# Attention stack on one core: the front projected once and spread through DRAM, null keys' halves in one product, and waits between GpSimd's pieces

## The chip, the cores and the metric

One core of a Trainium2 chip. TensorE (PE) multiplies, VectorE (DVE) and ScalarE (ACT) work on whole tiles in SBUF and PSUM, GpSimd (POOL) does elementwise work on SBUF, SyncE (SP) issues the DMAs. Each engine runs its instructions in program order and waits on semaphores. The metric is the device time of one launch in microseconds, median of the runs.

## The reference

The input is x, 16 sequences of 512 rows by 128 (float32). Four residual blocks follow each other, each sequence on its own:

- attention A: layer norm, one product to q, k, v (16 heads of 8), scores under a mask (a causal window of 128 keys, and every 64th key), softmax, weights times v, a product with Wproj;
- a feed-forward block: layer norm, a mix with the row before, two products, a sigmoid gate times a product of a squared ReLU;
- attention B: two layer norms, q and k of 16 heads of 64 normalised and scaled, two learned "null" keys and values ahead of the sequence's, a bias by distance, causal softmax, weights times v, a product with Wout;
- the feed-forward block again.

## The kernel before

Products that must be exact to float32 are done in halves: a value is a float16 (the high half) plus a float16 rest (the low half), and `product` (L539 to L544) issues three matmuls: high by high, low by high, high by low.

The work of a sequence is cut into five streams of numbered steps. F is the front: attention A and its feed-forward block (136 steps). P projects q, k and v of attention B (54). Z finds the peaks of the scores, the null keys' scores and, at its end, the output product and the last feed-forward block (58). S computes scores (40, two for each of 20 fills of 1024 columns). V multiplies the weights by v (16, one a head). Three sequences are under way at once. The order in which an engine takes steps is written out by hand: `WEAVE` holds for each engine a string of 304 letters, which is repeated, and `LAG` says how many letters of a stream pass before its first step. One run through the string is one sequence more; it is called a period here.

The front's keys and queries of attention A are kept as `ka4` and `qa4`: four groups of four heads, and in each group 96 rows: for a head, its 8 dimensions three times (high, high, low for keys; high, low, high for queries), so that one matmul sums the three terms. Rows 96 to 128 hold the softmax shift. To get there, the weights are written in the setup already spread out so (`wa4`, L757 to L769), and front steps F6 to F13 run eight products, one for each of keys and queries and group, each of three matmuls of 512 columns. ACT copies the high half (L1318), DVE writes the stacked rows with one instruction (L1537). TensorE and ACT may run two products ahead.

GpSimd then makes `km` (`mask_keys`, L850): for each group and each block of 128 keys, a copy of the keys for each head with the other heads' rows zeroed, in two pieces of two heads. Three blocks at F8 to F11 (24 pieces, then 4 small ones for the every-64th keys), the fourth block later, when a buffer comes free. Front steps F17 to F20 on TensorE are the first four peaks of attention A, and wait each for the masks of one group more. GpSimd's other work is the low halves: `kql` at the 16 fan steps of P (two pieces each, L887) and `pl` at the 20 fills of S (four pieces each, L899). V of a head waits for `pl` of the fills that it reads; ACT's exponential of a fill waits for `pl` of the fill three before.

`b_nulls` (L1166) scores the null keys: for each of two halves of the heads, four row blocks and four pairs, a `product` with the keys' high half `nkh` and low half `nkl` (4 columns each), and a bias matmul a block: 52 matmuls. DVE copies the result (L1625).

SP only loads the next sequence's x (at the front's step AM, which is 125) and stores a finished one (last step of Z).

## Time and profile before

| | |
|---|---|
| median of 3 runs | 2687.88 us (2686.08 to 2690.68) |
| the profiled execution | 2687.76 us, its span 2686.0 us |
| mean granted TensorE clock | 0.971 |
| PE busy | 2507.0 us, 93% |
| DVE, ACT, POOL busy | 1964.2 (73%), 1754.1 (65%), 1471.4 (55%) |
| DMA | 16.42 MB, mean 6 GB/s |

A line of the page's groups is: line, engine, operation, tile written and tiles read, count, then busy us, mean ns of one, and the engine's idle time just before with what ended it. Matmuls are pipelined, and each is shown with its full passage; what one costs the engine is the distance to the next one's start.

### The profile page before, as it was taken

The page shows a single profiled execution, that of the slowest core. Times are in us where ns is not written, and L with a number is a line of the kernel's source. Part 1 is how long each engine was busy: PE and PEld are TensorE (multiplying, and loading weights), DVE is VectorE, ACT ScalarE, POOL GpSimd, SP SyncE. Part 2 cuts the span into 40 slices and gives each one's busy share as a digit, 9 for nine tenths or more (in the row PEclk, how much of TensorE's full clock was granted, in tenths as well). Part 3 has the DMA queues.
Part 4 walks back from the last instruction along what each step waited for, and adds up shares of the span by engine and source line. Part 5 has one row for each costly group of instructions (what it writes and reads, how often), then busy time and mean ns, then how long its engine had stood idle before and what let it go on. Part 6 is the DMA issues. An engine that isn't in the chain of part 4 may idle for free.

```text
span 2686.0 us, 84556 instructions
## 1 busy us (share of the span) xinstructions
PE 2507.0 (93%) x34932; PEld 1626.1 (61%) x34932; DVE 1964.2 (73%) x4280; ACT 1754.1 (65%) x2775; POOL 1471.4 (55%) x2448
## 2 busy tenths in 40 slices
PE   2769999999999999999999999999999999999977
PEld 0335757657575765757566575756657575665746
DVE  6358595977869587695958769596886959688572
ACT  1246757667675766768577676867767686776755
POOL 3024737556473755647375663746566374656455
PEclk9779999999999999999999999999999999999988
DMA  1000000000000000000000000000000000000000
GB/s 43 1 5 2 7 5 6 6 2 6 6 7 5 7 6 2 6 6 7 5 6 2 6 6 6 7 5 7 2 6 6 6 7 5 6 2 6 2 5 6
DMA packets 20567, 16.42 MB, mean 6 GB/s; under 512 B 1856, under 2 KB 19936, under 8 KB 20064
## 3 DMA queue, kind: packets, MB, share of 16 engines
q1 hardware_dynamic: 20192, 11.02, 1.4%
q8 instruction: 284, 4.65, 0.7%
q14 instruction: 91, 0.75, 0.1%
HBM read 6.82 MB, written 4.19 MB: 4 GB/s over the span
## 4 chain that ended last, share of the span: by engine, by line
PE 70%; DVE 14%; POOL 10%; ACT 3%; issue 2%; DVEq 0%
PE scores_b L1192 11%; POOL km L853 8%; PE out_a L1001 5%; PE scores_a L979 4%; PE peaks_a L943 4%; PE scores_a L982 3%; PE peaks_b L1258 3%; PE scores_b L542 3%; PE peaks_a L947 3%; PE peaks_b L1153 3%; PE scores_b L544 2%; PE scores_b L543 2%; DVE scratch L1619 2%; PE out_b L1224 2%; DVE tops L1638 2%
## 5 line engine op out<-in xcount | busy, mean ns | idle before, releaser
L899 POOL TENSOR_TENSOR pl<-scratch,ph 128x256 f16<-128x256 f32 x1280 | 818.6, 671 | 286.6 <-ACT ph L537 285.9
L853 POOL TENSOR_TENSOR km<-front_space,head_rows 96x256 f16<-96x256 f16 x512 | 302.5, 622 | 503.8 <-PE scores_a L982 378.4
L887 POOL TENSOR_TENSOR kql<-scratch,kqh 128x256 f16<-128x256 f32 x512 | 333.0, 684 | 394.2 <-ACT kqh L537 394.2
L1416 ACT ACTIVATE scratch<-scores_b 128x1024 f32<-128x1024 f32 x320 | 326.7, 1021 | 118.4 <-PE scores_b L1202 99.5
L1638 DVE TENSOR_REDUCE tops<-peaks_b 128x2 f32<-128x1024 f32 (+2 forms) x384 | 320.9, 864 | 77.5 <-PE peaks_b L1162 74.2
L1339 ACT ACTIVATE front_space<-scores_a 128x512 f32<-128x512 f32 x448 | 265.2, 592 | 162.9 <-PE scores_a L982 161.5
L1483 DVE TENSOR_REDUCE amin<-peaks_a 128x2 f32<-128x512 f32 (+1 forms) x448 | 307.0, 685 | 63.5 <-PE peaks_a L947 62.1
L537 ACT ACTIVATE ph<-scratch 128x1024 f16<-128x1024 f32 x320 | 338.0, 1056 | 17.2 <-PE out_b L1226 13.8
L1224 PE MATMUL out_b<-vbh,ph 128*128 128x65 f16 x2560 | 285.7, 194 | 0.0
L1226 PE MATMUL out_b<-vbh,pl 128*128 128x65 f16 x2560 | 285.1, 194 | 0.0
L1225 PE MATMUL out_b<-vbl,ph 128*128 128x64 f16 x2560 | 284.7, 193 | 0.0
L1224 PEld LDWEIGHTS out_b<-vbh,ph 128*128 128x128 f16 x2560 | 243.1, 98 | 4.7
L1225 PEld LDWEIGHTS out_b<-vbl,ph 128*128 128x128 f16 x2560 | 240.3, 99 | 0.0
L1226 PEld LDWEIGHTS out_b<-vbh,pl 128*128 128x128 f16 x2560 | 237.7, 97 | 0.0
L1377 ACT ACTIVATE ph<-scores_b 128x512 f32<-128x512 f32 x256 | 152.9, 597 | 129.5 <-PE scores_b L544 120.8
L537 ACT ACTIVATE kqh<-scratch 128x512 f16<-128x512 f32 x256 | 158.8, 625 | 97.8 <-DVE scratch L1619 96.2
L943 PE MATMUL peaks_a<-mask_a,identb 128*128 128x512 bf16 x448 | 177.7, 397 | 24.9 <-POOL km L853 7.8
L1662 DVE RECIPROCAL rden_b<-out_b 128x4 f32<-128x4 f32 x256 | 45.6, 178 | 203.6 <-PE out_b L1226 202.5
L1600 DVE COPY scratch<-scores_b 128x512 f32<-128x512 f32 x256 | 171.5, 683 | 22.8 <-ACT ph L1377 21.7
L1217 PE MATMUL out_b<-nvx,pnx 96*128 96x65 f16 x1024 | 183.2, 197 | 1.2 <-DVE work_space L1665 1.1
L979 PE MATMUL scores_a<-mask_t,identb 128*128 128x512 bf16 x448 | 178.0, 397 | 5.1 <-ACT front_space L1339 4.0
L1001 PE MATMUL out_a<-front_space,va 128*9 128x128 f32 x3584 | 181.1, 281 | 1.1 <-ACT front_space L1339 1.1
(319 smaller groups left out, 6707.4 us busy)
## 6 DMA issues: line engine op xcount, KB each, us to landing
x_in<-in_L_attn_a_x SPq DMA_DIRECT2D x16, 256.0 KB, 2.9
out<-x_b SPq DMA_DIRECT2D x16, 256.0 KB, 2.3
kqh<-in_L_attn_b_Wkv SPq DMA_DIRECT2D x1, 1024.0 KB, 4.8
scratch<-in_L_attn_b_Wq SPq DMA_DIRECT2D x1, 512.0 KB
wout<-in_L_attn_b_Wout SPq DMA_DIRECT2D x1, 512.0 KB
scratch<-in_L_attn_a_Wqkv SPq DMA_DIRECT2D x1, 192.0 KB
nv_sb<-in_L_attn_b_null_kv SPq DMA_DIRECT2D x12, 4.0 KB
wproj<-in_L_attn_a_Wproj SPq DMA_DIRECT2D x1, 64.0 KB
```

The costliest lines, as they stand in the source:

```text
L537: return nc.scalar.activation(o, i, ACT.Copy, **kw)
L853: ins = nc.gpsimd.tensor_tensor(km[0:ROWS, kt % 3, g * GR + j:g * GR + j + 2, :], ka4[0:ROWS, g, kt * P:(kt + 1) * P].unsqueeze(1).broadca ...
L887: ins = nc.gpsimd.tensor_tensor(kql[:, a % 8 // 4, pair_of(a), s], raw[:, a % 8, s], kqh[:, a % 8 // 4, pair_of(a), s], ALU.subtract)
L899: ins = nc.gpsimd.tensor_tensor(pl[:, f % RING, s], pf[:, f % 3, s], ph[:, f % RING, s], ALU.subtract)
L1001: ins = pe.matmul(to(h), va[:, kt, h, :], prob_a[:, t % 3, r * P:(r + 1) * P], start=(g == 0 and c == 0), stop=True, skip_group_check=True)
L1192: pe.matmul(Z1[:, 512 * j + col:512 * j + col + w], left(r, h), right(r, h), start=first, stop=False, skip_group_check=True)
L1224: pe.matmul(o, hi, vh, start=False, stop=False, skip_group_check=True)
L1225: pe.matmul(o[:, 0:DB], hi, vl, start=False, stop=False, skip_group_check=True)
L1226: ins = pe.matmul(o, lo, vh, start=False, stop=True, skip_group_check=True)
L1416: act.activation(pf[:, f % 3, :], Z1[:], ACT.Exp).then_inc(b_exp, 1)
L1483: v.tensor_reduce(amin[:, i % 2, h0:h0 + nh, 0], SA[:].rearrange("p (h k) -> p h k", h=nh), AX.X, ALU.min).then_inc(a_peak, 1)
L1638: ins = v.tensor_reduce(tops[:, b // 4, i, 2 * b % HH:2 * b % HH + 2, NN], banks[:, :, col:col + (i + 1) * P], AX.X, ALU.max)
```

## The change

1. The front's weights are no longer spread: `wa2h` and `wa2l` hold them as they are, and F6 and F7 run one product each (keys, then queries; 128 rows are all 16 heads). ACT copies the high half and DVE subtracts to the low half, into `hl`. At SP's front steps 8 to 11 the halves are written to a DRAM tensor `kept` (256 KB for keys, 256 KB for queries), and read back three times each, 32 rows of all groups a time, to `ka4` and `qa4` (six DMAs of 128 KB). Rows are now ordered part, head, dimension within a group, and `head_rows` follows. `mask_keys` waits for all three reads of the keys, the first peak for those of the queries. Matmuls of the peaks read rows 0 to 96 alone.
2. The null keys' halves lie side by side in `nkx`; the query's high half is multiplied with both at once (8 columns), its low half with the high keys: 36 matmuls for 52. DVE adds the two with a reduction in place of the copy.
3. GpSimd waits, between the pieces of one step of `mask_keys`, `kql` and `pl`, for the piece before (`order.done`).
4. The strings of `WEAVE` and the numbers of `LAG` are other ones for POOL, PE, ACT, DVE and SP.

```diff
-        "ZZZZ... (SP)
+        "FZZZ... (SP)
...
-    "SP": {"F": 10, "P": 108, "Z": 116, "S": 80, "V": 32},
+    "SP": {"F": 261, "P": 108, "Z": 232, "S": 80, "V": 32},
     "POOL": {"F": 125, "P": 108, "Z": 116, "S": 80, "V": 32},
-    "PE": {"F": 96, "P": 85, "Z": 120, "S": 81, "V": 32},
-    "ACT": {"F": 94, "P": 84, "Z": 120, "S": 80, "V": 32},
-    "DVE": {"F": 113, "P": 98, "Z": 127, "S": 80, "V": 32},
+    "PE": {"F": 44, "P": 58, "Z": 106, "S": 81, "V": 32},
+    "ACT": {"F": 9, "P": 54, "Z": 101, "S": 62, "V": 32},
+    "DVE": {"F": 41, "P": 57, "Z": 105, "S": 80, "V": 32},
...
-                done(v.memset(wa4[:], 0.0))
                 for kind, sc in ((0, -WS), (1, WS)):
...
-                            ins = v.tensor_scalar(stack[:, g, :, r, :], w[:, g, :, :], sc, None, ALU.mult)
+                    ins = v.tensor_scalar(wa2[:, kind, :], wa_sb[:, kind * D:(kind + 1) * D], sc, None, ALU.mult)
                 done(ins)
...
+                done(v.tensor_copy(wa2h[:], wa2))
+                done(v.tensor_tensor(wa2l[:], wa2, wa2h[:], ALU.subtract))
...
+                    def stack(dst, kind, parts, stacked):
+
+                        for r, part in enumerate(parts):
+                            sp.dma_start(dst[r * 32:(r + 1) * 32, :, :],
+                                         kept[kind].rearrange("(g p) k s -> p g k s", g=GR)[:, :, part, :]).then_inc(stacked, 16)
+
                     def front(n):
+                        if n == 8:
+                            sp.wait_ge(a_lo, at(a_lo, 1))
...
+                            sp.dma_start(kept[0], hl[:, 0:2, :]).then_inc(a_kept, 16)
+                        if n == 9:
+                            sp.wait_ge(a_lo, at(a_lo, 2))
...
+                            sp.dma_start(kept[1], hl[:, 2:4, :]).then_inc(a_qkept, 16)
+                        if n == 10:
+                            sp.wait_ge(a_kept, at(a_kept, 16))
+                            stack(ka4, 0, (0, 0, 1), a_stacked)
+                        if n == 11:
+                            sp.wait_ge(a_qkept, at(a_qkept, 16))
+                            stack(qa4, 1, (0, 1, 0), a_qstack)
...
+                            if j == 0:
+                                order.done(ins)
                         ins.then_inc(a_masked if kt == 3 else a_keys, 1)
...
-                            pool.wait_ge(a_stacked, at(a_stacked, g + 1))
+                            pool.wait_ge(a_stacked, at(a_stacked, STACKS))
...
+                                if j < 3:
+                                    order.done(ins)
                             ins.then_inc(b_plo, 1)
...
-                        if 6 <= n < 14:
+                        if 6 <= n < 8:
                             a = n - 6
...
-                            product(PROJ_A[a % 2][:], wa4h[:, kind, grp, :], wa4l[:, kind, grp, :], xh_a[:], xl_a[:]
-                                    ).then_inc(a_proj, 1)
+                            product(PROJ_A[a][:], wa2h[:, 1 - a, :], wa2l[:, 1 - a, :], xh_a[:], xl_a[:]).then_inc(a_proj, 1)
...
+                                pe.matmul(oo[:, :, :, at_], kqh[:, Q, b, s], kk[:, :, :, of],
+                                          start=(i == 0 and b == 4 * hf), stop=False, skip_group_check=True)
+                                pe.matmul(o[:, :, at_], kql[:, Q, b, s], kk[:, 0, :, of], start=False, stop=False, skip_group_check=True)
...
-                            copy(ht[:, a % 2, :], PROJ_A[a % 2][:]).then_inc(a_hi, 1)
+                            copy(hl[:, 2 * a, :], PROJ_A[a][:]).then_inc(a_hi, 1)
...
-                            v.scalar_tensor_tensor(out=dst[:, grp, :], in0=ht[:, a % 2, :], scalar=lo_rows[:, 2 * kind:2 * kind + 1],
-                                                   in1=PROJ_A[a % 2][:], op0=ALU.mult, op1=ALU.add).then_inc(a_stacked, 1)
+                            v.tensor_tensor(hl[:, 2 * a + 1, :], PROJ_A[a][:], hl[:, 2 * a, :], ALU.subtract).then_inc(a_lo, 1)
...
-                        v.tensor_copy(tops[:, hf, :, :, 0:NN], Z0[:, 0:T * NN * HH].rearrange("p (i n h) -> p i h n", i=T, n=NN)
-                                      ).then_inc(b_null, 1)
+                        halves = Z0[:, 0:2 * T * NN * HH].rearrange("p (x n m) -> p m n x", x=2, n=NN)
+                        v.tensor_reduce(tops[:, hf, :, :, 0:NN].rearrange("p i h n -> p (i h) n"), halves, AX.X, ALU.add).then_inc(b_null, 1)
```

Where steps stand in TensorE's string of 304 letters: from F6 to the first peak (F17) lie 24 letters before and 37 after; between F17 and the last output of attention A (F124) 234 before and 208 after, and between F17 and F20, the peak that needs the last group of masks, 9 before and 16 after. In the 37 letters between, TensorE finds F7, F14 and F15, two score fills, six V steps, four output products (y) and four turns of Z, two turns and three q/k products of P. On GpSimd the last fill's `pl` stood after the first group of masks, and stands before it now.

## Rows read from the trace of the kernel before

**Rows 1.** Page, its parts 4 (chain, shares) and 5 (costliest groups)
```profile
PE 70%; DVE 14%; POOL 10%; ACT 3%; issue 2%; DVEq 0%
...
L899 POOL TENSOR_TENSOR pl<-scratch,ph 128x256 f16<-128x256 f32 x1280 | 818.6, 671 | 286.6 <-ACT ph L537 285.9
```

**Rows 2.** Busy time by stretch: us, engines (count), granted clock, DMA
```profile
615.20:2347.70 1732.50, 1694.16 (x24017) 1111.31 (x24015) 1325.80 (x2850) 1197.71 (x1904) 1006.69 (x1629) 0.99 0.02 5
```

**Rows 3.** SP's timeline: start us, us, engine line op, tile
```profile
148.28 152.49 SPq L835 DMA_DIRECT2D x_in<-in_L_attn_a_x  x2
...
2347.66 0.37 SPq L835 DMA_DIRECT2D x_in<-in_L_attn_a_x  x1
```

**Rows 4.** Waits, TensorE: us in total, times, longest us
```profile
PE peaks_a L943 <- POOL km L853: 7.8, 15, 1.4
```

**Rows 5.** Chain that ended last, 1300 to 1460 us: start us, us, what
```profile
1426.91 0.67 DVE front_space L1537
1427.64 3.46 POOL km L853 x6
...
1433.62 10.73 POOL km L853 x18
1444.49 0.38 PE peaks_a L943
```

**Rows 6.** TensorE's timeline from 1424 us
```profile
1424.62 0.39 PE L542 MATMUL scores_a<-front_xn,wa4h 128*128 128x512 f16 x1
...
1425.92 0.20 PE L1217 MATMUL out_b<-nvx,pnx 96*128 96x65 f16 x1
...
1426.96 1.14 PE L1258 MATMUL peaks_b<-wout,scratch 128*128 128x128 f32 x8
1427.93 0.60 PE L1253 MATMUL peaks_b<-ident,work_space 128*128 128x128 f32 x4
1428.37 0.38 PE L542 MATMUL scores_a<-front_xn,wa4h 128*128 128x512 f16 x1
```

**Rows 7.** TensorE's timeline, a null step from 1349.7 us
```profile
1349.80 0.16 PE L542 MATMUL peaks_b<-nkh,kqh 128*128 128x4 f16 x1
...
1350.00 0.16 PE L544 MATMUL peaks_b<-nkl,kqh 128*128 128x4 f16 x1
```

**Rows 8.** Groups by line and form, VectorE: busy, mean ns, idle before
```profile
L1537 DVE SCALAR_TENSOR_TENSOR front_space<-front_space,lo_rows,out_a 128x512 f16<-128x512 f16 x64 | 47.4, 741 | 1.1 <-ACT front_space L537 1.1
...
L1445 DVE TENSOR_SCALAR proj_xn<-x_f,proj_mv,proj_rstd 128x128 f32<-128x128 f32 x64 | 34.3, 597 | 0.0
...
L1445 DVE TENSOR_SCALAR pl<-x_b,back_mv,back_rstd 128x128 f32<-128x128 f32 x64 | 17.9, 348 | 0.7 <-ACT back_rstd L1283 0.7
...
L1625 DVE COPY tops<-peaks_b 128x64 f32<-128x64 f32 x32 | 7.2, 225 | 45.7 <-PE peaks_b L1175 45.7
```

**Rows 9.** GpSimd's timeline, one low-half step
```profile
1431.07 2.55 POOL L899 TENSOR_TENSOR pl<-scratch,ph 128x256 f16<-128x256 f32 x4
```

**Rows 10.** GpSimd's timeline in the setup, each waiting for the last
```profile
2.24 0.29 POOL L601 TENSOR_SCALAR_AFFINE_SELECT mask_a<-mask_a 128x128 bf16<-128x128 bf16 x1
2.67 0.29 POOL L603 TENSOR_SCALAR_AFFINE_SELECT mask_a<-mask_a 128x128 bf16<-128x128 bf16 x1
```

**Rows 11.** DMA issues, 457 to 2348 us: KB each, us to landing
```profile
x_in<-in_L_attn_a_x SPq DMA_DIRECT2D x13, 256.0 KB, 2.9
out<-x_b SPq DMA_DIRECT2D x12, 256.0 KB, 2.3
```

**Rows 12.** Timeline of the setup, VectorE
```profile
29.54 0.91 DVE L757 MEMSET scratch<- 128x1024 f32 x1 [0.16 <-issue]
...
33.39 1.23 DVE L769 TENSOR_TENSOR wa4l<-scratch,wa4h 128x1024 f16<-128x1024 f32 x1
```

**Rows 13.** GpSimd's timeline, first masks and last low-half steps
```profile
52.22 13.72 POOL L853 TENSOR_TENSOR km<-front_space,head_rows 96x256 f16<-96x256 f16 x24 [40.87 <-DVE front_space L1537]
...
2630.51 12.66 POOL L899 TENSOR_TENSOR pl<-scratch,ph 128x256 f16<-128x256 f32 x20 [1.77 <-ACT ph L537]
```

More of the change, by code:

```diff
@@ L198, in program @@
         qa4 = half(front_space, 2 * S, 4 * S)
-        ht = half(front_space, 4 * S, 5 * S)
+        hl = half(front_space, 4 * S, 6 * S)
         prob_a = front_space[:, 4 * S:7 * S].rearrange("p (n s) -> p n s", s=S)
@@ L242, in program @@
         epsb = sb("epsb", [P, 4])
-        wa4h = sb("wa4h", [P, 2, GR, P], F16)
-        wa4l = sb("wa4l", [P, 2, GR, P], F16)
+        kept = nc.dram_tensor("kept", [2, P, 2, S], F16).ap()
+        wa2h = sb("wa2h", [P, 2, D], F16)
+        wa2l = sb("wa2l", [P, 2, D], F16)
         wavh = sb("wavh", [P, D], F16)
@@ L259, in program @@
         odd = sb("odd", [P, NN * H])
[L260 to L261 removed]
+        nkx = sb("nkx", [P, 2, NN * H], F16)
+        nkh, nkl = nkx[:, 0, :], nkx[:, 1, :]
         nv_sb = sb("nv_sb", [NROWS, 2, DB])
@@ L330, in program @@
         a_hi = sem("a_hi")
+        a_lo = sem("a_lo")
+        a_qstack = sem("a_qstack")
+        a_kept = sem("a_kept")
+        a_qkept = sem("a_qkept")
         a_stacked = sem("a_stacked")
@@ L848, in _ @@
                 def _(pool):
+                    order = Order(pool, pool_order)
                     def mask_keys(kt, g):
@@ L899, in scores @@
                                 ins = nc.gpsimd.tensor_tensor(pl[:, f % RING, s], pf[:, f % 3, s], ph[:, f % RING, s], ALU.subtract)
+                                if j < 3:
+                                    order.done(ins)
                             ins.then_inc(b_plo, 1)
@@ L959, in a_glob @@
                         for g in range(GR):
-                            ins = pe.matmul(SA[:, 0:n], qa4[:, g, i * P:(i + 1) * P], keys_at(g, n),
+                            ins = pe.matmul(SA[:, 0:n], qa4[0:ROWS, g, i * P:(i + 1) * P], keys_at(g, n)[0:ROWS, :],
                                             start=(g == 0), stop=(g == GR - 1))
@@ L1168, in b_nulls @@
                         for i in range(T):
-                            o = Z0[:, i * NN * HH:(i + 1) * NN * HH].rearrange("p (n h) -> p n h", n=NN)
+                            oo = Z0[:, 0:2 * T * NN * HH].rearrange("p (x n i h) -> p i x n h", x=2, i=T, n=NN)[:, i]
+                            o = oo[:, 0]
+                            kk = nkx[:].rearrange("p x (n h) -> p x n h", n=NN)
                             for b in range(4 * hf, 4 * hf + 4):
                                 s = slice(i * P, (i + 1) * P)
-                                oo = o[:, :, 2 * b - HH * hf:2 * b - HH * hf + 2]
-                                kk, kl_ = [x[:].rearrange("p (n h) -> p n h", n=NN)[:, :, 2 * b:2 * b + 2] for x in (nkh, nkl)]
-                                ins = product(oo, kqh[:, Q, b, s], kql[:, Q, b, s], kk, kl_, first=(i == 0 and b == 4 * hf))
+                                at_, of = slice(2 * b - HH * hf, 2 * b - HH * hf + 2), slice(2 * b, 2 * b + 2)
+                                pe.matmul(oo[:, :, :, at_], kqh[:, Q, b, s], kk[:, :, :, of],
+                                          start=(i == 0 and b == 4 * hf), stop=False, skip_group_check=True)
+                                pe.matmul(o[:, :, at_], kql[:, Q, b, s], kk[:, 0, :, of], start=False, stop=False, skip_group_check=True)
                             ins = pe.matmul(o, aug_p[0:DB, hf, :], aug_n[0:DB, :, :], start=False, stop=True, skip_group_check=True)
```

77 lines of the change are left out of this document (31 added, 46 removed).

## The prediction

> **What bounds the kernel now.** First the windows: over eleven sequences TensorE is busy 1694 of 1732 us, at a granted clock of 0.99; no other engine passes 77% [rows 2]. Then SP's timeline for the length of a period: the load of the next x is issued once a sequence, at 148.28 and at 2347.66 us, fourteen periods later, so one period is 157.1 us [rows 3]. Before the first lies the setup with the first front, behind the last one more front and some 180 us in which a sequence runs through P, S, V and Z with no front beside it. Any gain is therefore mostly fifteen times what a period loses, plus the two ends.
>
> Busy TensorE is not TensorE as the bound: a matmul is shown with its full passage. The chain of waits says more: 70% of it is TensorE, 14% VectorE, 10% GpSimd [rows 1]. The reader is to look at where it leaves TensorE. At 1426.91 us, in the very stretch that the change rewrites, it runs over VectorE's first stacked rows and then over GpSimd's masks until TensorE's peak at 1444.49 [rows 5]: the eight products lie beside this chain, not on it. TensorE loses only 7.8 us in all by waiting for these masks [rows 4], because its string has just enough other work there. So taking six products out would give nothing without another order: TensorE would stand and wait for GpSimd. What the new strings do in this stretch decides.
>
> **Products.** Six matmuls and what is between take from 1424.62 to 1425.92 us, 0.217 us each and 0.65 a product [rows 6]. Six products fewer are 3.90 us of TensorE a period. VectorE drops eight instructions of 0.741 us for two subtractions; these read PSUM and SBUF at the same size, so I take the same 0.74: 4.4 us less [rows 8]. ScalarE drops six copies beside them. Both are worth nothing by themselves, since TensorE is the one to be fed; as an upper bound VectorE's 4.4 us by its share of the chain, 14%, is 0.6 us. I take 0.
>
> **Null keys.** Within a block the matmuls start every 0.025 us (eight steps in 0.20) [rows 7]. 32 fewer a period are 0.80 us; if eight columns cost twice as much as four, 32 of those left would each cost 0.025 more and the gain would be nil. So between 0 and 0.80; I take 0.80, since a matmul of 64 or 65 columns passes at nearly the same rate (the 34 of a V step take 1.04 us, 0.031 each) [rows 6]. VectorE's reduction replaces a copy of 0.225 us, twice a period [rows 8]; at double the input it costs at most 0.2 us more each, and TensorE goes to lift next, so 0 to 0.4 us on the path; I take 0. Together TensorE's work shrinks by 4.7 us a period.
>
> **The way through DRAM.** The trace has no such round trip. Its DMAs of 256 KB land 2.3 us (store) and 2.9 us (load) after issue, an issue takes SP 0.37 us [rows 3, 11]. After F6 starts, the keys' low half is there at about 2.3 us (product 0.65 and its passage, a copy of 0.6, a subtraction of 0.74, hand-overs). F7 comes a V step and a score fill later, some 3.2 us after F6, so its low half is there at 5.5; SP issues the queries' write before it can issue the keys' reads, since its queue is in order. The reads go out by 6.7 and land by 9.6 us (6.7 + 2.9). GpSimd's 24 masks follow, 3.46 us for six [rows 5], with waits (below) 3.9: groups ready at 13.5, 17.4, 21.3 and 25.2 us. Against this TensorE's own work from F6 to F17 is F6, F7, F14 and three q/k products at 0.65, F15 at 0.2, six V steps at 1.04, two fills that I put at the same, four y at 0.97 and six turns at 0.44 [rows 6]: 19.0 us, and with a fifth more for the short stalls between steps (my choice) 22.8. The first peak finds its masks 9 us early; the fourth, 16 letters and by such prices some 7 us on, at about 30 us against 25.2. So the trip is hidden, with nearly 5 us to spare. What is queued behind SP's waits is nothing urgent: the store of a finished sequence and the next load stand half a string away. Cost between 0 and, if nothing hid it, 9.6 - 3.0 = 6.6 us a period; I take 0.
>
> The Trainium skill (DMA: Bandwidth & Descriptors, "Anatomy of one DMA") has about 2 us fixed a DMA, mostly the receipt of the last write, which can be surprisingly long where the target is HBM; by it two DMAs in series are 4.6 us, which the two rows above bear out, and a long receipt would only use up the spare time.
>
> **GpSimd's waits.** A period has 60 between pieces of `pl`, 16 of `kql`, 16 of masks: 92. Four pieces take 2.55 us, each 0.671: they overlap by 0.045 us [rows 1, 9], and a wait loses at least that. In the setup, where each instruction waits for the last, 0.14 us lie between end and start [rows 10], so at most 0.185. I take 0.15, nearer to the row that has a wait: 13.8 us a period, on an engine busy 91.5 of 157.1 us (1006.69 / 11) [rows 2]. A `pl` step goes from 2.55 to 3.0 us, the 20 of them to 60 us. TensorE's new string spreads the fills over 114 letters, 57 us by their share and more by content, since the long V steps lie among them: the pace just holds, and bursts are met by the ring of three. Queued behind are ScalarE's exponential three fills on and the V steps. GpSimd idled 286 us before `pl` steps waiting for ScalarE [rows 1], 17.9 a period, which takes up the 9 us that `pl` waits cost. I take 0 in the full stretch; the bound is the first rival.
>
> **The ends.** Setup: VectorE spends 29.54 to 34.62 us on spreading the weights [rows 12]; four small instructions of some 0.3 us replace it: -4 us. First front: nothing hides the trip, and GpSimd's first 24 masks are back to back, 13.72 us [rows 13]. They start 6.6 us later and take 16 waits more, 2.4 us: +9. Last sequence: GpSimd runs five `pl` steps without a gap (12.66 us) [rows 13], so it sets the pace there: 20 steps at 0.45 us are 9, less about 4 us that gaps take up: +5. Sum of the ends +10 us; between +3 (waits at 0.045) and +14.
>
> **Sum.** The profiled execution took 2687.76 us (span 2686.0), the median of the runs is 2687.88, so no correction. 2687.8 - 15 x 4.7 + 10 = 2627.3 us. Its own range, with half of the null keys' gain gone or the ends at their bounds, is 2612 to 2650.
>
> **Rivals.** (a) GpSimd takes much of the gain. Some of the 320 `pl` steps have no idle time before them, as the run of five in rows 13; I put them at three in ten. There the waits at the upper price, 60 x 0.185 x 0.3 = 3.3 us a period, reach ScalarE and TensorE. Left are 1.4 us: 2687.8 - 21 + 12 = 2679; with the middle price 2668. I put it at 2672. For it: rows 13. Against it: rows 1's idle time.
>
> (b) VectorE gains speed in the gaps. The same tensor_scalar of 128 x 128 takes 0.597 us beside GpSimd and 0.348 alone [rows 8]. If gaps or shorter queues on VectorE free 3 us more a period, the time is 2627 - 45 = 2582. For it: VectorE's 14% of the chain. Against: the slow instances slip in between pieces already.
>
> The Trainium skill (SBUF — State Buffer, "Who interferes with whom") states that VectorE and GpSimd share a port pair held for a whole instruction, and the loser is fully blocked. That rule also gives (c), for then a queued VectorE instruction can take the pair in every new gap.
>
> (c) GpSimd loses the port in the gaps: the next piece starts a VectorE instruction later. As a mechanism of this kernel: some 12 such instructions a period beside GpSimd at 0.35 us are 4 us more on GpSimd. That alone moves the time as in (a), and shares its chance.
>
> (d) Slower. The front's attention is squeezed: between F17 and F124 TensorE's string has 208 letters instead of 234, so 104 us of a period of 152.4 in place of 121. This stretch is a chain of its own, peak, reduction, lift, score, exponential, weights times v, one bank for the peaks; in the first sequence, nearly alone, it takes from the end of the masks at 65.9 to 148.3 us, 82 us [rows 3, 13]. With P and Z queued ahead of it on VectorE each link waits longer. TensorE is in order, so if it comes to 112 us, all 8 us more go to the period, and it is slower: 2687.8 + 15 x (8 - 4.7) + 10 = 2747; a milder 5.5 us gives 2710. It turns at 4 us. Against it: 22 us of slack in the plain count.
>
> (e) What is gained and what is lost cancel: 2688.
>
> **Chances.** Forecast 0.48; (a) with (c) 0.15; (b) 0.16; (d) 0.15; (e) 0.06. Likeliest 2627 us. The range that should hold it 8 times in 10 is 2572 to 2705: it leaves out the far ends of (b) and (d). The forecast's own range is 2612 to 2650. A change under 0.2% (5.4 us) can't be told from none. Faster 0.79, same 0.06, slower 0.15.
>
> **What would show it.** Loads of x every 152.4 us. The chain no longer over `km` before the first peaks; TensorE's waits for `km` under 10 us in all; reads of `kept` landed within 10 us of F6. `pl` pieces 0.77 to 0.86 us from start to start, GpSimd busy near 60%. Null steps of 36 matmuls in about 1.3 us. If the period is over 155 us, look for the longest new idle time on TensorE: at L943 behind masks (the trip), at `out_b` behind `pl` (waits), at L1001 or L979 (attention). The forecast is wrong if the period isn't within 1.5 us of 152.4 or if either end moves by over 20 us.

## The result: 2713.98 us, and the profile after

The changed kernel takes 2713.98 us (median of 4 runs, 2713.18 to 2715.01), the kernel before, on the same chip, 2689.05. The ratio is 1.0094, 95% interval 1.0077 to 1.0112: slower by 0.94%, where 2627 us and faster were forecast, and outside the range of 2572 to 2705.

First the loads of x in SP's timeline of the changed kernel (start us, us, engine line op, tile), the rows that answer to [rows 3]:

```profile
150.13 0.40 SPq L852 DMA_DIRECT2D x_in<-in_L_attn_a_x  x1
...
291.02 0.40 SPq L852 DMA_DIRECT2D x_in<-in_L_attn_a_x  x1
...
2349.44 0.40 SPq L852 DMA_DIRECT2D x_in<-in_L_attn_a_x  x1
```

From the first of these loads to the last there are 2199.3 us, as before (2347.66 - 148.28 = 2199.4): no gain at all in fourteen periods, where 66 us were forecast. The fill is 1.9 us longer, the stretch behind the last load 362.0 us (2711.4 - 2349.44) in place of 338.3: that is the loss. But the equality hides something. The new order starts the second front earlier, so its first period is 140.9 us and the other 13 are 158.34 each; before, the first was 152.1 and the others were 157.48. So the steady period did not fall by 4.7 us to the forecast 152.4 or so; it rose by 0.9.

Now the windows of these 13 periods (start:end, us, then each engine's busy us with its instructions, the granted clock, DMA share, GB/s), first of the kernel before, which answers to [rows 2] with two periods more at its beginning:

```profile
300.36:2347.66 2047.30, 2001.92 (x28382) 1313.02 (x28379) 1567.12 (x3368) 1415.56 (x2250) 1189.66 (x1925) 0.99 0.02 5
```

and of the changed kernel:

```profile
291.02:2349.44 2058.42, 1951.18 (x27731) 1267.27 (x27729) 1545.51 (x3289) 1369.90 (x2171) 1239.64 (x1924) 1.00 0.05 14
```

Read the gap between the first two numbers, not the busy time. TensorE had nothing in hand for 45.4 of 2047 us before, 3.5 a period; after, it is 107.2 of 2058, 8.2 a period. The 4.7 us of TensorE that the forecast took out are out (the steps show it, below), and 4.7 us of waiting are in.

The waits of TensorE in the same 13 periods of the changed kernel (engine, tile, line, what was waited for: us in total, times, longest us):

```profile
PE peaks_b L935 <- DVE pl L1478: 18.3, 13, 1.7
PE peaks_a L935 <- DVE front_space L1478: 16.0, 13, 1.6
PE peaks_a L1072 <- DVE oa L1534: 9.3, 26, 0.5
PE peaks_a L1079 <- ACT ot L544: 8.0, 13, 0.6
PE peaks_a L968 <- DVE amin L1505: 7.0, 26, 0.3
PE peaks_a L1085 <- ACT oat L544: 6.0, 13, 0.5
...
PE peaks_a L1082 <- ACT pg L1356: 4.7, 13, 0.4
```

Before, the same view had none of these but `amin`, and nothing longer than

```profile
PE peaks_b L1153 <- DVE tops L1638: 8.2, 13, 0.6
PE peaks_a L943 <- POOL km L853: 6.0, 13, 0.5
```

GpSimd's masks, on which [rows 4] and the whole argument about the trip rested, are gone from the list of after: in the steady periods TensorE does not wait for `km` at all. It waits once a period each for the two normalised inputs of the mixing steps (L935, VectorE) and at every link at the end of the front's attention (`oa`, `ot`, `oat`).

The page's chain of after (shares of the span), beside [rows 1]:

```profile
PE 73%; DVE 15%; issue 4%; POOL 3%; ACT 3%; DMA 0%; SPq 0%; DVEq 0%; POOLq 0%; ACTq 0%
```

GpSimd's share fell from 10% to 3%, as wanted, and no one engine took it: TensorE +3, "issue" (waiting for nothing that the profile shows) +2, VectorE +1.

### The profile page after: what moved, and what is told of

It is laid out like the page before. It is cut to its first block, busy times and chain, and to the rows that moved or that the text cites. A ratio compares the mean times of both kernels' runs of the same rounds, so it can differ in the third digit from the quotient of the medians.

```text
span 2711.4 us, 82704 instructions
## 1 busy us (share of the span) xinstructions
PE 2449.0 (90%) x34132; PEld 1576.2 (58%) x34132; DVE 1928.5 (71%) x4158; ACT 1697.4 (63%) x2679; POOL 1532.6 (57%) x2448
## 4 chain that ended last, share of the span: by engine, by line
PE 73%; DVE 15%; issue 4%; POOL 3%; ACT 3%; DMA 0%; SPq 0%; DVEq 0%; POOLq 0%; ACTq 0%
PE scores_b L1216 8%; PE out_a L1026 5%; PE peaks_a L968 4%; PE scores_a L1004 4%; PE peaks_b L1174 4%; PE peaks_b L1282 4%; PE scores_a L1007 3%; PE peaks_a L972 3%; PE scores_b L549 3%; PE peaks_b L1178 2%; PE out_b L1248 2%; DVE front_xn L1467 2%; PE scores_b L551 2%; PE out_b L1250 2%; POOL pl L921 2%
## 5 line engine op out<-in xcount | busy, mean ns | idle before, releaser
L921 POOL TENSOR_TENSOR pl<-scratch,ph 128x256 f16<-128x256 f32 x1280 | 860.6, 678 | 238.7 <-ACT ph L544 162.7
L871 POOL TENSOR_TENSOR km<-front_space,head_rows 96x256 f16<-96x256 f16 x512 | 312.0, 623 | 561.5 <-PE scores_a L1007 376.0
L907 POOL TENSOR_TENSOR kql<-scratch,kqh 128x256 f16<-128x256 f32 x512 | 342.0, 682 | 348.1 <-ACT kqh L544 328.1
```

Source lines behind the costliest of these rows:

```text
L871: ins = nc.gpsimd.tensor_tensor(km[0:ROWS, kt % 3, g * GR + j:g * GR + j + 2, :], ka4[0:ROWS, g, kt * P:(kt + 1) * P].unsqueeze(1).broadca ...
L907: ins = nc.gpsimd.tensor_tensor(kql[:, a % 8 // 4, pair_of(a), s], raw[:, a % 8, s], kqh[:, a % 8 // 4, pair_of(a), s], ALU.subtract)
L921: ins = nc.gpsimd.tensor_tensor(pl[:, f % RING, s], pf[:, f % 3, s], ph[:, f % RING, s], ALU.subtract)
```

## The trip, in the trace of after

One front of the changed kernel, F6 at 1272.4 us. SP's timeline, then VectorE's, then GpSimd's (start us, us, what, idle before and its releaser):

```profile
1278.99 0.34 SPq L836 DMA_DIRECT2D kept<-front_space  x1
1282.18 0.34 SPq L841 DMA_DIRECT2D kept<-front_space  x1
1282.57 4.41 SPq L828 DMA_DIRECT2D front_space<-kept  x6
...
1274.83 2.99 DVE L1467 TENSOR_SCALAR proj_xn<-x_f,proj_mv,proj_rstd 128x128 f32<-128x128 f32 x4
...
1278.28 0.68 DVE L1557 TENSOR_TENSOR front_space<-scores_a,front_space 128x512 f16<-128x512 f32 x1
...
1287.11 15.74 POOL L871 TENSOR_TENSOR km<-front_space,head_rows 96x256 f16<-96x256 f16 x24 [3.62 <-DMA front_space<-kept]
```

The keys' low half is there 6.6 us after F6 (forecast 2.3): ScalarE copies their high half only at 1277.32, behind the copies and exponentials of two score fills, and VectorE has a layer norm in front of the subtraction. The reads go out at 10.2 us behind the queries' write and the masks start at 14.7 (forecast 9.6). From there the forecast's pace held: the 24 masks take 15.74 us (forecast 15.6), the last is there at 30.4 us, and F20 starts at 31.1 (forecast "about 30"; over 13 periods the mean is 31.2). The trip was 5 us longer than forecast, and the spare 5 us took it up. What releases F20 is no mask but VectorE's reduction `amin` before it (0.19 us of waiting).

The null step (TensorE's timeline) has its 36 matmuls at the old spacing, 8 columns for the price of 4:

```profile
1396.18 0.17 PE L1196 MATMUL peaks_b<-nkx,kqh 128*128 128x8 f16 x1
1396.21 0.16 PE L1198 MATMUL peaks_b<-nkx,kql 128*128 128x4 f16 x1
1396.24 0.17 PE L1196 MATMUL peaks_b<-nkx,kqh 128*128 128x8 f16 x1
```

One step goes from 1.93 us to 1.53, so 0.80 a period; the products from 5.18 us a period to 1.31. Both terms of the sum are exact.

## Experiments: the parts one by one

Times are medians; "before" was 2686 to 2688 us beside each of these runs and 2689.05 beside the result, so a run and the changed kernel must differ by clearly more than 3 us to be told apart. "Waits" are TensorE's in 13 middle periods, divided by 13; "half clock" is how long the granted clock stood at 1.2 GHz in them, in us in all. Two edits come first, the null part alone on the kernel before, and everything but the null part.

**b_null**: before, with `nkx`, `b_nulls` and `b_null_of` of the changed kernel.

```diff
-  52 matmuls a sequence half: nkh x kqh, nkh x kql, nkl x kqh
+  36 matmuls a sequence half: nkx (both halves) x kqh, nkh x kql
```

> The kernel before with nothing changed but the null keys (both halves in one matmul, 36 instead of 52 matmuls a sequence; VectorE's reading of the peaks becomes a sum over the halves). TensorE's own time falls by 0.8 us a period by the cadence of 0.025 us a matmul and the 16 matmuls left out of each of two steps: theory N (that alone counts) expects 2688 - 13 = 2675 us. Theory C (in the changed kernel the null part was worth 31 us, most of it TensorE's half clock after the null steps) expects 2655 to 2665 us, with the half clock in the 13 middle periods below 30 us in place of 47.8.

Measured 2670.71 us, ratio 0.994 (0.9928 to 0.9952), period 156.61 us. It is 16 us faster than before, near theory N: 13 us are TensorE's own time, half clock fell from 47.8 to 34.1 us and gives up to 7. This is the version that beats both kernels.

**a_nonull**: the changed kernel with the null part of before.

> The changed kernel with the null keys' products and copy as before (52 matmuls in place of 36, a copy in place of a reduction). Theory 1: TensorE's time is paid in full, 0.80 us a period: 10 to 14 us slower than the changed kernel, 2724 to 2728 us. Rival: VectorE or GpSimd sets the pace there and the 16 matmuls were hidden: within 3 us of 2714.

Measured 2744.66 us, ratio 1.0209. So the null part is worth 31 us there, more than either case of the expectation: 13 are TensorE's own, and half clock is 73.5 us without it and 17.2 with it.

**b_waits**: before, with GpSimd's 92 waits and nothing else.

```diff
+                            if j == 0:
+                                order.done(ins)
```

> The kernel before with GpSimd's waits alone. Theory 1: 92 waits a period at 0.12 us lie beside TensorE except at the ends: 3 to 15 us slower than before, 2691 to 2703 us. Theory 2: the waits are what made the change slower: 25 us or more slower, 2713 or more. Third: the gaps let VectorE reach SBUF sooner and it is faster than before.

Measured 2730.83 us, ratio 1.0158 (1.0144 to 1.0171), period 160.31. Where it goes is one row, in place of [rows 4] (TensorE's waits over the whole run):

```profile
PE peaks_a L951 <- POOL km L855: 33.1, 16, 2.7
```

In before's order the waits lengthen GpSimd's masks and TensorE stands at F20 for them, 33.1 us in place of 7.8. That row has 25 of the 43 us that are lost; where the other 18 go was not found. The forecast's price of a wait was near: the start-to-start distance of `pl` pieces goes from 627 to 747 ns, 0.12 us a wait (0.15 taken).

**a_nowait**: the changed kernel without any of them.

> The changed kernel without GpSimd's waits between the pieces of a step; all else as changed. Theory 1: the waits cost only where GpSimd sets the pace, in the last sequence and the first masks (0.12 us each by the trace): 3 to 10 us faster than the changed kernel, 2704 to 2711 us. Theory 2: they cost in every period, 60 a period at 0.12 us in the score fills: 25 us or more faster, under 2690 us.

Measured 2784.07 us, ratio 1.0364 (1.0347 to 1.0382): in the new order the same waits gain 70 us, where both theories had the kernel without them faster. VectorE's timeline of this run, and GpSimd's beside it:

```profile
1199.06 0.69 DVE L1487 TENSOR_TENSOR pl<-peaks_b,pl 128x512 f32<-128x512 f32 x1 [0.17 <-PE peaks_b L945]
1199.78 4.27 DVE L1491 TENSOR_TENSOR x_b<-pl,x_b 128x512 f32<-128x512 f32 x1
1203.97 0.68 DVE L1497 TENSOR_REDUCE amin<-peaks_a 128x2 f32<-128x512 f32 x1
...
1199.07 5.51 POOL L903 TENSOR_TENSOR kql<-scratch,kqh 128x256 f16<-128x256 f32 x8
```

and the same addition in the changed kernel, with the waits:

```profile
1168.24 0.69 DVE L1499 TENSOR_TENSOR x_b<-pl,x_b 128x512 f32<-128x512 f32 x1
...
1167.64 4.58 POOL L907 TENSOR_TENSOR kql<-scratch,kqh 128x256 f16<-128x256 f32 x6
```

An addition of 0.69 us takes 4.27 us beside eight subtractions of GpSimd without a gap, in 14 of the 16 sequences. TensorE waits for the reduction `amin` queued behind it (its timeline):

```profile
1204.71 0.61 PE L960 MATMUL peaks_a<-mask_a,identb 128*128 128x512 bf16 x1 [3.57 <-DVE amin L1497]
```

and its clock follows (windows; the clock is the third number from the end):

```profile
1199.00:1203.80 4.80, 1.98 (x19) 0.83 (x17) 4.71 (x2) 1.91 (x4) 4.80 (x9) 1.00 0.00 0
1203.80:1210.60 6.80, 5.89 (x34) 2.77 (x35) 4.98 (x9) 1.75 (x3) 2.65 (x5) 0.50 0.13 39
```

TensorE is busy 1.98 of 4.80 us. The clock falls 0.9 us before the wait ends and stands at 1.2 GHz in place of 2.4 for 6.8 us, in 5.9 of which TensorE is at work. The Trainium skill (SBUF — State Buffer, "Who interferes with whom") says that VectorE and GpSimd share a port pair, held for a whole instruction, and that an operation of VectorE with two SBUF inputs contends with GpSimd's reads. The trace agrees, and goes beyond: the addition was held up for 3.6 us, as long as five of GpSimd's instructions of 0.69 us in a row, and not one.

**a_kqlwait**: the changed kernel with the waits of `kql` alone.

> The changed kernel with GpSimd's waits on the pieces of kql alone; none between those of km and pl. Theory K (of the 70 us that the waits are worth in the new order, the open port beside the kql run, where VectorE's residual add took 4.27 us without waits, is most): 2715 to 2735 us. Rival (the waits between the pl pieces are what opens the port for the layer norms at Z and V): 2760 to 2784 us. If the waits of km and pl only cost their 0.12 us a piece: below 2714 us.

Measured 2702.79 us (2694.83 to 2713.84), ratio 1.006: the 16 waits a period give all that 92 do, and the addition takes 0.69 us again. The other 76 cost 11 us (its six runs differ by 19 us; by the interval of its ratio the cost is 6 to 16), 10 of them behind the last load (351.8 in place of 361.9 us), where nothing covers them. That is the last case of the expectation, below 2714.

**b_null_kql**: b_null with those 16 waits.

> b_null with GpSimd's wait behind the first piece of each kql step, and no other wait. Theory W (in before's order no operation of VectorE stands blocked beside the kql run for long, so the wait brings little and costs 16 x 0.12 us on GpSimd beside idle time): 2665 to 2680 us, as b_null's 2670.7. Rival (the open port is worth much in this order too): below 2655 us. Rival (what made before with all waits 43 us slower lies in the kql run): above 2690 us.

Measured 2673.11 us, ratio 0.995 (0.9937 to 0.9962), the same as b_null. In before's order the addition takes 0.73 us without any wait, and with these 16 it takes 1.09 (why, no run shows). What the waits repair is a collision that the new order itself made.

## Experiments: order and trip

**a_oldorder**: the changed kernel with before's strings on TensorE, VectorE, ScalarE and GpSimd.

> The changed kernel with the strings and lags of before for TensorE, VectorE, ScalarE and GpSimd (SP keeps the new ones, which its DMAs need). Theory 1 (the new order costs): of the 25 us that the changed kernel's span lost, 21 lie behind the last sequence's front and 2 in the fifteen periods, and both come with the new strings. With the old ones the end is short again (y3 of the last sequence to the end 183 to 190 us instead of 204), while the masks now come late for the first four peaks (about 5 us a period lost again, 4.7 won), so the period stays near 157 to 159: 2690 to 2705 us. Theory 2 (GpSimd's waits cost): the order hardly matters, 2710 or more. Theory 3 (the trip through DRAM costs): with 24 letters instead of 37 to hide it, the masks hold every period up by 8 us and more, period over 161: above 2740 us.

Measured 2796.88 us, ratio 1.0406 (1.0391 to 1.042). TensorE's waits over the run:

```profile
PE out_b L1246 <- POOL pl L926: 129.5, 17, 10.0
```

GpSimd's last `pl` step of a sequence stands behind its first mask in that string, and the mask now waits for the trip. TensorE's timeline has one such wait, from 1491.6 to 1500.3 us, and the windows show the clock in it and behind it:

```profile
1500.31 0.24 PE L1246 MATMUL out_b<-nvx,pnx 96*128 96x65 f16 x1 [8.70 <-POOL pl L926]
```

```profile
1484.00:1494.20 10.20, 7.61 (x126) 6.45 (x120) 8.38 (x28) 5.79 (x12) 3.30 (x6) 1.00 0.41 128
1494.20:1504.40 10.20, 4.09 (x52) 4.03 (x53) 0.61 (x2) 0.73 (x2) 9.52 (x16) 0.50 0.01 4
```

The clock falls 2.6 us into this wait and stays at 1.2 GHz for 10.2 us, and so it does in every period (143.4 us in 13). Six of the 10.2 us are still the wait; in the 4.1 behind it TensorE works at half clock, which costs some 2 us more. The forecast had looked at what SP's waits hold up, not at what stands behind the wait for the reads on GpSimd.

**a_oldpe**: the same with the new string on GpSimd, where that step comes first.

> The changed kernel with the order of before on TensorE, VectorE and ScalarE, and the new order only on GpSimd (the last piece step of pl ahead of the first masks) and on SP. Theory O (the 9.2 us stall at V14 and the 10.2 us at half clock behind it in every period of the run with all old orders came from that one step standing behind the masks): the stall goes, the period falls from 164.5 to 152 to 157 us, and the time is 2600 to 2700 us, with the tail at 340 to 347 us. Rival (the new DRAM trip is too long for the old distance between F6 and F17, whatever GpSimd's order is): the wait moves to F17 to F20, where TensorE waits 5 to 10 us a period for masks, and the time stays above 2740 us.

Measured 2748.23 us, ratio 1.0233. The wait at V14 went as theory O says, but it came back as the rival says: TensorE waits 6.3 us a period for `km` at F18 to F20.

**b_kept**: a_oldpe without GpSimd's waits, and with the keys' reads ahead of the queries' write. So it is b_null with the six products gone and the trip in their place.

> The kernel before with the null part and the front kept in DRAM (keys' reads ahead of the queries' write), before's order on TensorE, VectorE and ScalarE, GpSimd's last pl step ahead of its first masks, and no waits on GpSimd. So it is the run b_null with the products changed. Theory M (the products bring their 3.9 us a period, and the late masks take it again at F17 to F20, 4.8 us a period in a_oldpe, less about 1 us for the earlier reads): 2665 to 2685 us, F17 to F20 waiting 3 to 4 us a period. Rival G (GpSimd's back-to-back kql run blocks VectorE also in this order, as in a_nowait): over 2720 us. If the trip is hidden: 2615 us.

Measured 2720.33 us, ratio 1.0128 (1.0113 to 1.0144), and the period 159.58 against 156.61 for b_null: 3.0 us a period more for 3.9 us less of work, 6.9 us in all. It is slower than theory M had it and touches rival G's number, but G's mechanism isn't there: the addition beside `kql` takes 0.72 us. TensorE's waits in 13 periods:

```profile
PE peaks_a L965 <- POOL km L874: 45.4, 34, 3.7
PE peaks_a L965 <- DMA front_space<-kept: 29.7, 10, 4.4
```

5.8 us a period, against 0.5 for `km` in b_null. Why, is in windows of F6 to F17 and F17 to F20, first before, then b_kept:

```profile
1266.70:1280.70 14.00, 14.00 (x211) 11.11 (x208) 13.14 (x33) 10.18 (x18) 13.18 (x23) 1.00 0.01 3
1280.70:1286.50 5.80, 5.38 (x32) 3.09 (x30) 5.43 (x9) 3.47 (x7) 5.80 (x11) 1.00 0.00 0
```

```profile
1281.51:1294.92 13.41, 10.47 (x196) 9.34 (x190) 8.90 (x29) 7.44 (x13) 8.81 (x16) 1.00 0.30 99
1294.92:1305.21 10.29, 7.23 (x30) 3.25 (x31) 4.77 (x7) 2.98 (x5) 10.29 (x20) 0.83 0.00 1
```

F6 to F17 takes 13.4 us instead of 14.0 though 3.9 us of TensorE's work left it (10.47 busy, 3 us idle: the queries' reads). Then GpSimd is busy 10.29 of 10.29 us and TensorE 7.23. Before, GpSimd began its masks 3.0 us after F6, while VectorE was still stacking; through the trip all four groups come at once, and it begins 9.4 us after F6 (mean of 13 periods: 8.7). Over 13 periods half clock rose from 34.1 to 64.8 us, up to 1.2 us a period of the 6.9.

**b_kept_half** and **b_null_half**: b_kept and b_null with half of the masks of the front's first three key blocks left out, so what they compute is not the reference's.

```diff
-                        for j in range(0, GR, 2):
+                        for j in range(0, GR if kt == 3 else 2, 2):
```

> b_kept (2720.3 us) in which GpSimd writes only the first half of each of the twelve groups of masks of the front (heads 0 and 1 of each four for the first three key tiles; the rest of km keeps what it had, so the attention of those heads is not the reference's). The masks then take 7 us in place of 14.2. Theory T (in before's order the products' 3.9 us are a real saving, and the trip and the masks behind it are all that took it: F20 then comes at most 16.5 us after F6 instead of 23.7): TensorE's waits for masks go, those for the queries' reads (2.3 us a period) stay, and the time is 2650 to 2675 us, the upper end if the clock's dips stay. Rival (TensorE cannot use those 3.9 us in this order anyway, because VectorE or ScalarE set the pace of the stretch): over 2695 us.

> The control: b_null (2670.7 us, the eight products and no trip) with the same half of the masks left out. TensorE waited only 0.5 us a period for masks there. Theory T: 2660 to 2671 us. Rival (fewer masks help by themselves, through VectorE's port or through the order behind F20): below 2655 us.

Measured 2667.73 us (ratio 0.9913, 0.9895 to 0.9931) and 2666.93 us (0.9922). Without half of GpSimd's masks b_kept loses 52.6 us, the control 3.8. GpSimd's timeline (12 masks, start 9.3 us after F6 at 1258.22):

```profile
1267.53 7.35 POOL L875 TENSOR_TENSOR km<-front_space,head_rows 96x256 f16<-96x256 f16 x12 [2.56 <-DMA front_space<-kept]
```

TensorE's waits for `km` fall from 3.5 to 0.5 us a period; F6 to F17 still takes 13.1 us here, so the wait for the queries' reads stays. F20 comes 20.2 us after F6 in the mean of 13 periods (b_kept 23.1), not the 16.5 of the expectation. So VectorE and ScalarE did not bound this stretch, and the late masks take some 49 us. But both runs end level, so even now the six products left out show as no gain: the queries' reads (some 2.5 us a period) and half clock (64.8 us against 27.3, up to 1.4 a period) still take their 3.9 us.

**k_shift**: b_kept with F17 to F20 moved behind seven to nine steps of P and Z that need neither trip nor masks, on three engines.

```diff
-TensorE: F17 P6 P7 F18 Z42 P8 F19 Z43 P9 F20 Z44 F21 F22 Z45 P10 ...
+TensorE: P6 Z42 P7 Z43 F17 Z44 P8 Z45 F18 P9 P10 P11 F19 P12 P13 F20 ...
```

> b_kept (front kept in DRAM, null change, before's order, no waits on GpSimd, 2720.3 us) with one stretch of the order moved on TensorE, VectorE and ScalarE: the steps F17 to F20 (the first four peaks, which need the queries' reads and the four masks) stand 7 to 9 steps of the projection and of the end of Z later, which need neither. In b_kept TensorE waited 3.0 us a period for the queries' reads and 3.5 us for the masks. Theory D (distance: the products' saving is real, and what took it is only that the trip had too little work in front of it): both waits fall below 1.5 us together, and the time is 2625 to 2665 us. Rival V (VectorE's row of peaks and copies is what is short there, so that the moved steps come late further on): waits for km and the reads fall, others rise as much, and the time stays at 2700 to 2725 us.

Measured 2718.13 us (2710.23 to 2725.47), ratio 1.0118: nothing, as rival V says. TensorE's waits in 13 periods:

```profile
PE peaks_a L965 <- DVE amin L1502: 22.0, 32, 1.6
PE peaks_a L965 <- ACT front_space L549: 13.0, 26, 0.7
PE out_b L1110 <- ACT ph L1396: 8.9, 13, 0.7
```

Waits for reads and masks fell from 5.8 to 0.6 us a period, those for VectorE and ScalarE rose from 2.6 to 5.8. And F20 still comes 23.4 us after F6 (23.7; the means of 13 periods are both 23.1), since GpSimd sets it, and F41 20.5 us after F20 (20.4), though six steps of P and Z, some 4.6 us, had been taken out from between:

```profile
1305.93:1326.48 20.55, 18.78 (x129) 9.17 (x130) 16.46 (x40) 10.73 (x20) 0.62 (x4) 0.83 0.00 1
```

Here the clock is 0.83; half clock rose from 64.8 to 95.6 us, at most 1.2 us a period. How much of the 20.5 us is that and how much the chain of peaks itself stays open.

**a_mix3**: the changed kernel with the two steps of TensorE that wait longest (L935) moved, by three steps and by one.

> The changed kernel with two steps of TensorE alone moved: the transposes at the start of the mixing step of Z three steps later (behind two peaks and a sum) and those of F one step later (behind V2). In the changed kernel TensorE waited 1.4 and 1.2 us a period for VectorE there. Theory D (these waits are only a matter of the distance that the new order gives the layer norm, and nothing waits behind them): 1.5 to 2.5 us a period go, 2675 to 2690 us. Rival S (VectorE's chain of that mixing step is what the next steps wait for anyway, so the wait comes back at the step behind it): 2707 to 2716 us.

Measured 2739.76 us, ratio 1.0193 (1.0179 to 1.0207), 26 us worse, under neither theory. The two rows of L935 went from the list, and these came in their place:

```profile
PE peaks_a L973 <- DVE amin L1510: 31.3, 27, 2.2
PE scores_b L554 <- DVE vbl L1637: 15.6, 13, 1.6
```

VectorE keeps its own order, so it stands at the mixing step until TensorE comes, and all that is queued behind it on VectorE comes later; half clock rose from 17.2 to 82.1 us. A step can't be moved on one engine alone.

**a_keysfirst**: the changed kernel with the keys' reads issued ahead of the queries' write.

> The changed kernel with the keys' reads issued ahead of the queries' write on SP. In the changed kernel the keys' reads were issued at 10.2 us after F6 behind the queries' write. Theory T (the masks start when the keys' reads land): the masks start 1 to 3 us earlier, the queries' reads land up to 1 us later; TensorE's wait at F20 (0.78 us a period) falls below 0.3 us and the time falls by 0 to 10 us (2704 to 2714 us). Rival (the new order was made for the later masks, and masks that come earlier only stand against other work of VectorE): 2714 to 2725 us.

Measured 2707.09 us, ratio 1.008: 7 us less (4 by the ratios to before), though the masks, ready 1.3 to 1.6 us earlier, release nothing: F20 waits 0.19 us for `amin` in both. The mechanism that I gave is not what gained it.

## Experiments: the end

**a_endwait**: no waits on `kql` and `pl` in the last sequence. **a_tail**: before's order for all that is left behind the last front.

> The changed kernel without GpSimd's waits on kql and pl in the last sequence alone. Theory W (that chain, 40 pl steps with three waits of 0.12 us in a stretch with no cover, costs the end about 10 us, by the 9.4 us between the ends of a_kqlwait and the changed kernel): the stretch from the last y3 to the end falls from 203.9 to 193 to 197 us and the time to 2702 to 2707 us. Rival (the waits also open the port there and pay for themselves): 2711 to 2720 us.

> The changed kernel with the order of before for the steps that are left behind the front of the last sequence, on every engine; until then nothing differs. Theory E (the order moved the projection of the last sequence 15 us later behind its front, and that is what the end lost beside GpSimd's waits): the stretch from the last y3 to the end falls from 203.9 to 187 to 192 us, the period stays at 158.3, the time is 2697 to 2702 us. Rival (the end is longer because GpSimd's waits have no cover there, whatever the order): the stretch stays above 198 us, the time above 2707 us.

Measured 2710.73 us (1.0091) and 2708.32 us (1.0081). From the last y3 (F124) to the end the changed kernel takes 203.9 us, before 182.6; a_endwait takes 198.7, a_tail 197.8 us. Each gives some 5 to 6 us of 21 in this stretch; in the time a_endwait gives 3 us, which is not clear of noise, and misses its range. The rest is no delay: at the last y3 TensorE has 41.2 us of work of the sequence before it left in the new order, 29.0 in the old one (its steps' own time, summed), and from there to the end it is busy 163.0 us in place of 148.8. The new order runs the front further ahead. That shortened the first period by 11 us (140.9 against 152.1) and is paid back here, 12.2 us. a_tail could not take that back, which is why it missed its range.

**a_comb**: a_kqlwait, a_keysfirst and a_tail together.

> The changed kernel with three single edits together: GpSimd's waits on the kql pieces alone (alone 11 us below the changed kernel), the keys' reads ahead of the queries' write (7 us), and before's order for what is left behind the last front (6 us). Theory A (the three act in different places, so they add): 2686 to 2694 us, no faster than before and above b_null's 2670.7. Rival (the first and the third both act in the end stretch and overlap there): 2694 to 2703 us.

Measured 2686.06 us, ratio 0.9992 (0.9983 to 1.0001). The three add up within the noise (11, 7 and 6 are 24 us; 27.9 measured), and bring the changed kernel level with before, 15 us above b_null.

## Why the prediction was wrong

**The terms of the sum that were right.** Products -3.9 and null keys -0.8 us a period: measured 3.87 and 0.80. The price of a wait, 0.15: 0.12. GpSimd's share, "near 60%": 57%. The setup, -4: F6 of the first sequence starts at 45.1 us in place of 49.3. The trip as such was hidden: TensorE doesn't wait for `km` in the steady periods, though the reads landed at 14.7 us and not at 9.6. The chain is off the masks, as "what would show it" asked.

**What was right by luck.** The ends, +10: with the steady period's rise taken out (13 x 0.86 = 11.2 of the span's 25.4 us) they are +14, the upper bound. But they are made of other parts than the forecast's: the fill +1.9 (forecast +5), the first period -11.1 (not forecast) and the stretch behind the last load +23.6 (forecast +5). F20 at 31 us for "about 30" is of the same kind: F6 to F17 takes 19.8 us (forecast 22.8, and 19.0 before the fifth that I added), F17 to F20 11.5 (forecast 7). Two slips of the text itself: the bounds that it names, half of the null keys' gain and ends of +3 to +14, give 2620 to 2637 us and not 2612 to 2650; and beside its 4.6 us for two DMAs in series stand rows that add up to 5.2 (the trip's write and reads did take 2.0 and 2.6).

**The step that failed.** It is the step from "TensorE's work shrinks by 4.7 us a period" to "2687.8 - 15 x 4.7": 4.7 was multiplied by 15 as if TensorE's other waits would stay, so the new order's waits for VectorE and ScalarE stood in the sum at nothing. They are 4.7 us a period. The prediction said "what the new strings do in this stretch decides" and then looked at that stretch alone. Two things follow from the runs.

First, the trip was hidden only by a price. In before's order it costs 6.9 us a period, 3.9 that the products save and 3.0 on top (b_kept): the bound "6.6 us a period if nothing hid it" was near, and that was the right reading of [rows 5]. The new order hides it by putting 19.8 us between F6 and F17 in place of 14.0, and 31.2 between F6 and F20 in place of 19.9 (means of 13 periods).

Second, these 11 us came out of the rest of the front, since the period is no longer. F17 to F124 went from 120.8 to 106.8 us (means; forecast 104), and there TensorE now waits at links that never showed before: `oa`, `ot`, `oat` and `pg`, 28 us in 13 periods, 2.2 each. The mixing steps' inputs add 2.6 a period, 1.4 of them within F17 to F124 and 1.2 in the front's mixing step behind it. That is rival (d) as a mechanism, and half of it in size: the stretch is 2.8 us over the 104, where (d)'s milder case had 5.5 us and 2710, at a turning point of 4. The other 3.1 us by which the period misses 152.4 lie outside the stretch, and the end did the rest; that the time came out at 2714, beside the milder case's 2710, is in part chance. Rival (d) had 0.15. Against it stood "22 us of slack in the plain count"; a count of TensorE's work is no slack when each link waits for VectorE or ScalarE in their order. This reading rests on the lists of waits before and after: the new order was not tried alone, with the eight products and no trip, and the one attempt to take two of the waits out (a_mix3) made it slower.

**VectorE beside GpSimd.** Rival (b) expected faster VectorE instructions in the gaps, (c) the reverse. Both occur and neither decided. The layer norm's pieces in front of the two waits at L935 went up, from 348 and 347 ns [rows 8 has the first] to

```profile
L1467 DVE TENSOR_SCALAR pl<-x_b,back_mv,back_rstd 128x128 f32<-128x128 f32 x64 | 34.7, 603 | 0.7 <-ACT back_rstd L1307 0.7
L1467 DVE TENSOR_SCALAR front_xn<-x_a,front_mv,front_rstd 128x128 f32<-128x128 f32 x64 | 30.3, 536 | 0.7 <-ACT front_rstd L1307 0.7
```

since they now lie beside masks and `pl`. Four of them each are 1.8 us more a period, of 2.6 us of waiting. That this is the cause of those waits was argued, not tried; the additions `x_f` and `x_b` went the other way (1169 to 693 and 753 to 707 ns).

**What "GpSimd waits out each piece" does.** I priced it at nothing in the steady stretch and +5 at the end. It costs 43 us in before's order and gains 70 in the new one, where the 16 waits of `kql` are enough. I had the waits as a cost on GpSimd's clock and never asked which VectorE instruction, placed beside which run of GpSimd, they were opening the port for.

**What stays open.** Of the period's +0.86 us, -4.7 (work), +4.7 (waits) and -1.2 (half clock 47.8 to 17.2 us in 13 periods, counted at half) leave some 2 us that no row of waits lists. They lie in what the trace calls busy: TensorE's busy time fell by 3.9 us a period (2001.92 to 1951.18 in 13), not by 4.7 + 1.2. The chain's "issue" share, up from 2% to 4% of the span, may be the same. Why a_keysfirst gains 7 us, and what sets F20 to F41 in k_shift, was not found.

## To carry over

A saving on the engine that bounds a kernel counts only once the waits of every other stretch are re-read under the new order: sum the engine's idle time, not the work removed. When work of one engine is replaced by a trip through memory, look at the consumer behind it (here GpSimd's masks, which used to start with the first of four groups and now start after the last) and at what is queued behind the new wait on the consumer's engine. Try each part alone: the smallest one here, 16 matmuls less in each null step, was all of the gain.

## What the runs showed of the hardware

- VectorE's addition of two SBUF operands (128x512 f32) takes 0.69 to 1.2 us in most places and 4.27 us beside eight back-to-back subtractions of GpSimd (5.51 us); with GpSimd waiting after every first of two pieces (six in 4.58 us) it takes 0.69 again. In before's order it is the other way round: 0.73 us without the waits (b_null), 1.09 with them (b_null_kql). I had expected it to lose to one instruction at most.
- A wait of GpSimd on its own last instruction costs 0.12 us (627 to 747 ns from start to start).
- A matmul of 8 columns starts the next as soon as one of 4 does, 0.025 to 0.03 us.
- The clock falls while TensorE still waits. In a_oldorder, in a wait of 8.7 us, it stood at 1.2 GHz for 10.2 us, 4.1 of them with work behind the wait: about 2 us lost on top. In a_nowait, with a wait of 3.57 us, it stood there for 6.8 us, 5.9 of them with work: about 3 us on top. So the shorter wait cost nearly as much again, the longer one a quarter.
- A write of 256 KB to DRAM lands in 2.0 us and the reads of 128 KB in 2.6 (medians of 32 and 96).
